# Overflow tiles of a routed expert layer moved ahead of its main tiles, into buffers of their own

**Profiler page.** The page is one execution under the profiler, slowest core; times in us unless marked ns, Lnnn a source line. Parts: engine busy times, 40 slices in busy tenths (PEclk is TensorE's granted clock), DMA queues, the critical chain, the costliest instruction groups (busy, mean ns, idle before and its releaser), DMA issues.

```text
span 647.0 us, 12719 instructions
## 1 busy us (share of the span) xinstructions
PE 503.4 (78%) x3181; PEld 361.2 (56%) x3181; DVE 287.3 (44%) x910; ACT 276.9 (43%) x695; POOL 394.8 (61%) x336
## 2 busy tenths in 40 slices
PE   6899999899998977168988887878888886777700
PEld 2456657466555644027877666766776664655600
DVE  3577888888878854301322322222222222233300
ACT  2587777768675742003433333333333332122100
POOL 1302235675858677752878787887787786754630
PEclk9999999999999988568989999998989989799755
DMA  9922455849476797636999999999999999999667
GB/s 287 336 59 84 130 176 161 249 153 274 165 226 212 206 302 250 230 115 170 204 247 263 230 275 244 265 247 267 231 252 258 264 239 249 238 236 260 116 121 155
DMA packets 93373, 139.84 MB, mean 216 GB/s; under 512 B 9488, under 2 KB 77328, under 8 KB 92816
## 3 DMA queue, kind: packets, MB, share of 16 engines
q1 hardware_dynamic: 62416, 88.11, 43.8%
q0 software_dynamic: 28752, 45.30, 35.2%
q10 hardware_dynamic: 2160, 5.90, 2.7%
HBM read 70.07 MB, written 73.40 MB: 222 GB/s over the span
## 4 chain that ended last, share of the span: by engine, by line
DMA 29%; PE 25%; issue 14%; DVE 11%; POOL 9%; DVEq 5%; ACT 3%; SPq 1%; POOLq 1%; ACTq 1%
DMA acc<-y,xt 13%; DMA xt<-rows 8%; PE psS L1107 6%; DMA out_dram<-y,xt 4%; POOL acc L523 4%; PE psS L921 4%; POOL rows L504 3%; DVE neg_max L692 3%; PE psS L939 2%; PE psM L998 2%; DMA out_dram<-acc 2%; PE psM L1098 2%; POOL out_dram L523 2%; DMA rows<-row_sb,slot_ix 2%; PE psS L925 2%
## 5 line engine op out<-in xcount | busy, mean ns | idle before, releaser
L523 POOL DMA_INDIRECT acc<-y,xt x114 | 176.9, 1552 | 63.4 <-issue 29.1
L1107 PE MATMUL psS<-xtT,w_sb 128*128 128x256 f32 (+1 forms) x712 | 160.2, 372 | 0.7 <-issue 0.4
L504 POOL DMA_INDIRECT rows<-row_sb,slot_ix x128 | 123.5, 965 | 44.6 <-issue 44.3
L1107 PEld LDWEIGHTS psS<-xtT,w_sb 128*128 128x128 f32 x712 | 124.9, 204 | 15.4 <-issue 3.2
L877 DVE TENSOR_TENSOR hid<-gate,psS 128x256 f32<-128x256 f32 (+1 forms) x89 | 34.1, 384 | 181.1 <-ACT gate L663 179.6
L1098 PE MATMUL psM<-consts_sb,xt 128*128 128x128 f32 x306 | 52.4, 288 | 57.1 <-DMA xt<-rows 56.8
L558 ACT ACTIVATE probs<-psS,neg_max 128x128 f32<-128x128 f32 (+1 forms) x256 | 84.8, 445 | 19.1 <-DVE neg_max L692 19.0
L648 ACT COPY xtT<-psM 128x512 f32<-128x512 f32 (+1 forms) x89 | 46.7, 526 | 104.9 <-PE psM L1098 103.7
L1098 PEld LDWEIGHTS psM<-consts_sb,xt 128*128 128x128 f32 x306 | 35.1, 144 | 83.6 <-DMA xt<-rows 58.3
L523 POOL DMA_INDIRECT out_dram<-y,xt x39 | 60.6, 1554 | 28.8 <-DVE y L883 17.2
L663 ACT ACTIVATE gate<-psS 128x256 f32<-128x256 f32 (+1 forms) x89 | 31.4, 353 | 108.2 <-PE psS L1107 95.7
(11 more groups left out here) (130 smaller groups left out, 579.3 us busy)
## 6 DMA issues: line engine op xcount, KB each, us to landing
w_sb<-wexpert SPq DMA_DIRECT2D x74, 384.0 KB, 5.3
rows<-zeros SPq DMA_DIRECT2D x64, 321.0 KB
xt<-rows SPq DMA_DIRECT2D x64, 321.0 KB, 4.5
w_sb<-wexpert ACTq DMA_DIRECT2D x15, 384.0 KB, 5.4
acc<-zeros SPq DMA_DIRECT2D x18, 256.0 KB
out_dram<-acc POOLq DMA_DIRECT2D x4, 1024.0 KB, 9.6
xt<-rows SPq DMA_DIRECT2D x25, 160.5 KB, 4.1
x_sb<-x SPq DMA_DIRECT2D x8, 256.0 KB, 3.3
```

Source lines behind the costliest of these rows:

```text
L504: nc.gpsimd.indirect_dma_start(rows, bass.IndirectOffsetOnAxis(ap=slot_ix[:, par, t, k:k + 1], axis=0), row_sb[:, par, t, :], None).then_i ...
L523: nc.gpsimd.indirect_dma_start(acc[ACC_OF[j]], bass.IndirectOffsetOnAxis(ap=xt[:, j, a, ID:ID + 1].bitcast(U32), axis=0), y[:, j, a, :], N ...
L1107: last = mm(psG[j % 2][:, gu * SLOTS:gu * SLOTS + nsub * P], w_sb[:, j, c * 2 * F + gu * F:c * 2 * F + (gu + 1) * F], xtT[:, j % 2, c, 0:n ...
```

**Timings so far.**

- time, median of 3 runs: 650.68 us (647.62 to 650.69)
- the profiled execution: its time / its span: 649.22 us / 647.0 us
- busy share of TensorE, VectorE, ScalarE, GpSimd: 78%, 44%, 43%, 61%
- chain that ended last: DMA, TensorE, issue: 29%, 25%, 14% of the span
- indirect adds, GpSimd L523, 114 into two accumulators and 39 into the output: 176.9 + 60.6 us
- indirect sends of rows, GpSimd L504, x128: 123.5 us
- weights of a tile, SyncE x74 and ScalarE x15, 384 KB each: 5.3 and 5.4 us to landing
- rows of a main tile x64, of an overflow tile x25: 4.5 and 4.1 us to landing

**Computes.**

```python
logits = x @ router_weight.T
probs = jax.nn.softmax(logits.astype(jnp.float32), axis=-1)
top_v, top_i = jax.lax.top_k(probs, TOP_K)          # TOP_K = 8, E = 64
comb = jnp.zeros((T, NUM_EXPERTS), dtype=probs.dtype)
comb = comb.at[jnp.arange(T)[:, None], top_i].add(top_v)
def body(acc, inputs):
    w_gu, w_d, c = inputs
    gate, up = jnp.split(x @ w_gu.T, 2, axis=-1)
    y = jax.nn.silu(gate) * up @ w_d.T
    return (acc + c[:, None] * y, None)
```

**Change tried.** Overflow tiles come first, with own row, weight and result buffers (`xt_o`, `w_o`, `y_o`, 8 each) and own semaphores. Their loads wait for all sent rows but those of the last batch. SyncE issues the main tiles' row loads after the last overflow load, and after the last sends. TensorE starts the main tiles when ScalarE and VectorE are through the overflow tiles; it no longer waits for the last sends ahead of its warm-up matmuls, which are 8 in place of 38. The first main add into each accumulator waits for the overflow adds to it. In the loop over overflow tiles, absent tiles are stepped over in pairs, not in eights. The width of an overflow tile is now a constant, `OW = 128`.

```diff
-WARM_START, WARM_ROTARY, WARM_STEP, WARM_ROOT, WARM_UNITS = 22, 10, 3, 24, 38
+WARM_START, WARM_ROTARY, WARM_STEP, WARM_ROOT, WARM_UNITS = 22, 10, 3, 24, 8
+PART = 2
...
+        w_o = sb("w_o", [P, NB, WCOLS])
+        xt_o = sb("xt_o", [OW, NB, ROW])
+        pcol_o = sb("pcol_o", [OW, NB])
+        y_o = sb("y_o", [OW, NB, D])
...
+        def run_over(eng, n_over, load=nothing, up=nothing, down=nothing):
             for m in range(NB):
+                over_tile(m, 0, m, n_over, eng, load, up, down)
             with eng.Fori(0, GROUPS) as group:
                 with eng.If(n_over > group * (SKIP * NB) + (NB - 2)):
                     with eng.Fori(0, SKIP) as k:
                         q = group * SKIP + k + 1
-                        with eng.If(n_over > q * NB - 2):
-                            for j in range(NB):
-                                extra(q * NB + j, q, j)
+                        for j0 in range(0, NB, PART):
+                            with eng.If(n_over > q * NB + (j0 - 2)):
+                                for j in range(j0, j0 + PART):
+                                    over_tile(q * NB + j, q, j, n_over, eng, load, up, down)
...
         def _(sp):
-                if isinstance(n, int) and n == 0:
-
-                    for p in range(2):
-                        for t in range(NT):
-                            sp.wait_ge(sent[p][t], B // 2 * TOPK * 16)
-                    sp.wait_ge(zero_stored, (2 * ((T + PAD) // PAD) + 1 + E) * 16)
+            for t in range(NT):
+                sp.wait_ge(sent[0][t], B // 2 * TOPK * 16)
+                sp.wait_ge(sent[1][t], (B // 2 - 1) * TOPK * 16)
+            sp.wait_ge(zero_stored, (2 * ((T + PAD) // PAD) + 1 + E) * 16)
+
+            def load_over(n, q, j, n_over):
+                own_weights = j in SP_LOADS or isinstance(n, int) and n < AHEAD
+                r0 = sp.value_load(table[0:1, bass.ds(n + OV_ROW, 1)], min_val=0, max_val=E * REGION - OW)
+                wait(sp, added_o[j], q * 16)
+                sp.dma_start(xt_o[:, j, :], rows[bass.ds(r0, OW), :]).then_inc(x_o_loaded[j], 16)
+                if own_weights:
+                    e = sp.value_load(table[0:1, bass.ds(n + OV_E, 1)], min_val=0, max_val=E - 1)
+                    wait(sp, down_o_ready, n - (NB - 1))
+                    load_over_weights(sp, e, j)
...
-            run_phase2(sp, load=load)
+            run_over(sp, over_count(sp), load=load_over)
+            for t in range(NT):
+                sp.wait_ge(sent[1][t], B // 2 * TOPK * 16)
+            run_main(sp, load=load)
...
         def _(pool):
+            def down_over(n, q, j):
+                pool.wait_ge(y_o_ready, n + 1)
+                back = LAST_ADD[j]
+                wait(pool, added_o[(j - back) % NB], (q + 1 if j >= back else q) * 16)
+                pool.sem_inc(pool_go, 1)
+                nc.gpsimd.indirect_dma_start(
+                    acc[ACC_OF[j]], bass.IndirectOffsetOnAxis(ap=xt_o[:, j, ID:ID + 1].bitcast(U32), axis=0),
+                    y_o[:, j, :], None, compute_op=ALU.add).then_inc(added_o[j], 16)
...
+                if isinstance(n, int) and n < 3:
+                    for j_o in range(NB):
+                        if ACC_OF[j_o] == ACC_OF[j]:
+                            with pool.If(n_over > j_o):
+                                pool.wait_ge(added_o[j_o], (n_over + (NB - 1 - j_o)) // NB * 16)
...
         def _(act):
+            run_over(act, over_count(act), load_over, up_over)
+            nc.scalar.activation(unused[:], ones[:], ACT.Silu).then_inc(over_done, 1)
+            run_main(act, load, up, down)
...
         def _(dve):
+            run_over(dve, over_count(dve), load_over, up_over, down_over)
+            dve.drain()
+            v.tensor_copy(over[:], over_start[:]).then_inc(over_done, 1)
+            run_main(dve, load, up, down)
...
         def _(pe):
-            pe.wait_ge(sent[1][0], B // 2 * TOPK * 16)
             keep_warm(WARM_UNITS)
...
-            run_phase2(pe, load, up, down)
+            run_over(pe, over_count(pe), load_over, up_over, down_over)
+            pe.wait_ge(over_done, 2)
+            run_main(pe, load, up, down)
```

More of the change, by code:

```diff
@@ L41 @@
 WCOLS = 2 * 2 * F + D
-OVER = max(min(k * ((T - SLOTS) // P), (T * TOPK - k * SLOTS + k * (P - 1)) // P) for k in range(1, E + 1))
+OW = 128
+OVER = max(min(k * ((T - SLOTS) // OW), (T * TOPK - k * SLOTS + k * (OW - 1)) // OW) for k in range(1, E + 1))
 NB = 8
@@ L206, in moe_block @@
         summed = [sem(f"summed{half}") for half in range(2)]
+        w_o_loaded = [sem(f"w_o_loaded{j}") for j in range(NB)]
+        x_o_loaded = [sem(f"x_o_loaded{j}") for j in range(NB)]
+        added_o = [sem(f"added_o{j}") for j in range(NB)]
+        xtT_o_in, xtT_o_ready, pcol_o_ready = sem("xtT_o_in"), sem("xtT_o_ready"), sem("pcol_o_ready")
+        gu_o_ready, gate_o_ready, hid_o_ready = sem("gu_o_ready"), sem("gate_o_ready"), sem("hid_o_ready")
+        down_o_ready, y_o_ready, over_done = sem("down_o_ready"), sem("y_o_ready"), sem("over_done")
+        pe_go = sem("pe_go")
         block = ctx.enter_context(nc.Block())
@@ L337, in run_phase1 @@
                 do(keep_odd, p, 5)
[L339 to L351, removed]
-            for m in range(NB):
-                main(m, 0, m)
-            with eng.Fori(1, E // NB) as q:
-                for j in range(NB):
[L357 to L373, removed]
@@ new lines, in over_tile @@
+        def over_tile(m, q, j, n_over, eng, load, up, down):
+            if load is not nothing and (not isinstance(m, int) or m < OVER):
+                with eng.If(n_over > m):
+                    load(m, q, j, n_over)
+            if up is not nothing and (not isinstance(m, int) or m >= 1):
+                with eng.If(n_over > m - 1):
+                    up(m - 1, q if j >= 1 else q - 1, (j - 1) % NB)
+            if down is not nothing and (not isinstance(m, int) or m >= 2):
+                with eng.If(n_over > m - 2):
+                    down(m - 2, q if j >= 2 else q - 1, (j - 2) % NB)
@@ L377, in run_phase2, with main_tile, run_main @@
                         q = group * SKIP + k + 1
-                        with eng.If(n_over > q * NB - 2):
-                            for j in range(NB):
-                                extra(q * NB + j, q, j)
-        def adds_before(q, j, nsub):
-            return q * (16 * NT) if nsub == NT else (q - E // NB) * 16 + E // NB * 16 * NT
+                        for j0 in range(0, NB, PART):
+                            with eng.If(n_over > q * NB + (j0 - 2)):
+                                for j in range(j0, j0 + PART):
+                                    over_tile(q * NB + j, q, j, n_over, eng, load, up, down)
+        def main_tile(m, q, j, load, up, down):
+            if not isinstance(m, int) or m < E:
+                load(m, q, j)
+            if not isinstance(m, int) or 1 <= m <= E:
+                up(m - 1, q if j >= 1 else q - 1, (j - 1) % NB)
+            if not isinstance(m, int) or 2 <= m:
+                down(m - 2, q if j >= 2 else q - 1, (j - 2) % NB)
+        def run_main(eng, load=nothing, up=nothing, down=nothing):
+            for m in range(NB):
+                main_tile(m, 0, m, load, up, down)
+            with eng.Fori(1, E // NB) as q:
+                for j in range(NB):
+                    main_tile(q * NB + j, q, j, load, up, down)
+            for m in range(E, E + 2):
+                main_tile(m, m // NB, m % NB, load, up, down)
         def rows_of(dram, r0, n):
@@ L391, in load_weights, with load_over_weights, over_count @@
             eng.dma_start(w_sb[:, j, :], wexpert[bass.ds(e * P, P), :]).then_inc(w_loaded[j], 16)
+        def load_over_weights(eng, e, j):
+            eng.dma_start(w_o[:, j, :], wexpert[bass.ds(e * P, P), :]).then_inc(w_o_loaded[j], 16)
+        def over_count(eng):
+            return eng.value_load(table[0:1, N_OVER:N_OVER + 1], min_val=0, max_val=OVER)
         @block.sync
@@ L435, in _ @@
             sp.wait_ge(table_ready, 1)
[L437 to L449, removed]
-                if isinstance(n, int) and n == 0:
-                    for p in range(2):
-                        for t in range(NT):
-                            sp.wait_ge(sent[p][t], B // 2 * TOPK * 16)
-                    sp.wait_ge(zero_stored, (2 * ((T + PAD) // PAD) + 1 + E) * 16)
-                wait(sp, added[j], adds_before(q, j, nsub))
-                sp.dma_start(xt[:, j, 0:nsub, :], rows_of(rows, r0, nsub)).then_inc(x_loaded[j], 16)
-                if own_weights:
-                    wait(sp, down_ready, n - (NB - 1))
-                    load_weights(sp, e, j)
@@ new lines, in load @@
+            def load(n, q, j):
+                r0 = sp.value_load(table[0:1, bass.ds(n + MAIN, 1)], min_val=0, max_val=E * REGION - SLOTS)
+                wait(sp, added[j], q * 16 * NT)
+                sp.dma_start(xt[:, j, :, :], rows_of(rows, r0, NT)).then_inc(x_loaded[j], 16)
```

(136 more changed lines are left out.)

**Predicted.** The prediction took transfers to bound the tile stage: start at 270, plus 68 overflow, plus 259 main, minus 8 filling, plus 30 tail gives 619 us of span; 3.7 more for the median gives 623 us, range 612 to 637.

**Effect.** The edit saved 0.81% of the run time.

The changed kernel takes 643.24 us (median of 12 runs, 640.23 to 649.46); the kernel before took 648.72 us beside it. The ratio is 0.9919, interval 0.9891 to 0.9946: faster by 0.8%, or 5.5 us, far less than forecast. The profiled span went from 647.0 to 643.8 us.

The account below looks back on a forecast made before the run.

Parts of the forecast that it names:

- That takes 20 us off the path.: Start of the tile stage: overflow loads start at about 270 us, not 289.71, while GpSimd still sends; 20 us gained.
- Eight buffers: Start of the overflow tiles: eight own buffers let eight tiles load and compute before GpSimd can add, near 288 us.
- The second gain is the filling of the main pipeline: Between overflow and main tiles: first main loads run under the last overflow adds; 8 us gained, an estimate.
- The code stepped over between the stages costs little, since GpSimd's adds lag behind.: Between overflow and main tiles: stepped-over code costs little, as GpSimd's adds lag behind; no size given.
- The stage lengths: Tile stage: work per tile hardly changes, so 64 main tiles take 259 us and 25 overflow tiles 68 us.
- That transfers bound these stages: Tile stage of the expert layer: transfers bound the kernel, with DMA share 1.00 in main and 0.88 in overflow tiles.
- The tail: After the last add, from 617 us on in the kernel before: merging the accumulators stays at 30 us.
- The way to a slower end: Overflow tiles: loads and sends crowd, clock low, 4 us per tile not 2.7, no filling hidden; 663 us; slower 0.04.

**Why the prediction was wrong.**

The way was right, faster, but the size was not: 619 us of span were forecast where before had 647, a gain of 28; the span fell by 3.2 us and the median by 5.5. Of the 24.8 us of span between the two, 17.4 are missing where the stages meet (a gain of 8 forecast, a loss of 9.4 measured), 6.4 at the start (20 against 13.6) and 4.1 in the overflow adds; 3.0 came back in the main adds and at the end.

**The main cause of the outcome.** The end follows GpSimd's 153 adds, 1.86 us apart where nothing holds them up. The early overflow tiles brought the first add from 303.15 to 289.51 us, 13.6 us; with the early start alone undone the kernel took 661.5 us where the kernel before took 651.5, about 15 us more than with it. Of these 13.6 us, 9.4 were given back in a pause of GpSimd between the last overflow add and the first main add (9.68 us where before it was 0.31). About half of the pause is the engines' walk over the code of absent tiles: with this walk alone shortened from 4.85 to 1.10 us on VectorE (one loop group in place of four) the pause fell to 4.58 us and the time to 639.0 us, ratio 0.9856 to the kernel before.

**"That takes 20 us off the path."** The forecast let the overflow loads start at 270 in place of 290 us and counted all of it. The mechanism was right, the term was mis-sized. The first tile load moved from 289.71 to 272.49 us, which is 17 us, but the path goes through GpSimd, which sends until 289.21 us. The prediction said that GpSimd cannot add before 288, and still counted the whole shift of the loads. What counted was that before, GpSimd idled 15.42 us ahead of its first add; only this could be won. The first overflow result was scaled at 285.77 us and waited 3.7 us for GpSimd to be through with the sends, which is about the difference between 17.2 and 13.6. Eight buffers did not bring eight finished tiles either: SyncE's first overflow row loads are 2.3 to 2.8 us apart (272.49, 274.81, 277.13, 279.91 us), and two results were scaled when the first add began.

**"The second gain is the filling of the main pipeline", 8 us.** This step failed: it turned into a loss of 9.4 us. The first main rows were to load under the last overflow adds, which was to save the time that the pipeline takes to fill. So they did, from 349.17 us; but TensorE was not waiting for them. It may start main tiles only on a signal from VectorE, which came at 356.27 us, and the first result came 9 us after that. From 360 to 370 us the DMA share was 0.30. Loading the main rows earlier, behind the first eight overflow tiles, did not close the pause (11.5 us) and made the kernel slower, 653.6 us, since those loads delayed overflow tiles.

**"The code stepped over between the stages costs little, since GpSimd's adds lag behind."** This is the step that hid the loss. The adds do lag: the last one's issue ended at 357.37 us, 6 us after the last result at 351.42. But walk, signal and first main tile together take 14 us (351.42 to 365.44), and so outlast the lag by 8.1 us; 1.6 us in GpSimd's own conditions make up the 9.7 us of pause. What is off the critical path by a margin must be weighed against that margin, in microseconds.

**The stage lengths**, 259 and 68 us, were to stay, and nearly did: they were read from the loads; by the adds the main stage went from 250.1 to 247.6 us and the overflow stage from 63.8 to 67.9. The 4 us of the latter I do not explain: it was 64.6 us with absent tiles stepped over in eights and 66.4 us with the short walk, so much of it may be scatter. That transfers bound these stages, as the forecast held, was not tested: in the main stage the DMA share (1.04 to 1.05) and GpSimd's adds (238 of 248 us) are both near full. The tail stayed, as forecast (25.9 and 26.1 us from the start of the merging).

**The way to a slower end** in the forecast, 4 us per overflow tile, did not come: 67.86 / 25 = 2.7 us.

**What is left of the pause** without the walk is a wait for the last overflow add to land. With all 25 overflow tiles written out and no walk at all the pause was 3.62 us, and nearly the same, 3.54 us, with both stages also in one pipeline. In both the first main result was ready 3.4 us before its add; the last overflow add, which goes into the same accumulator, landed 3.9 and 3.8 us after its start, and the first main add began 1.3 us after that. With the short walk it was the same, 4.8 and 1.3 us. In the changed kernel that add had landed at about 362.3 us, before the result at 365.44, so there the walk and the first main tile came last. It stays open what two different accumulators at this place would save, and why the overflow adds took 4 us longer.

**What to carry to other kernels.**

Measure an earlier start at the engine that sets the end, not at the first instruction that moves: here the loads moved by 17 us, the adds by 13.6. Where two stages that shared one pipeline are parted, price the seam from the last result of one to the first result of the next, with the code that is walked over between them, and compare it with the work that the slowest engine still has in hand. A loop bounded for the worst case costs its walk on every engine, and it counts when a signal is sent only behind it. Where two adds into one accumulator meet at the seam, the landing of the first is a floor under the pause.

**What the runs showed of the hardware.**

- An add is issued every 1.86 us (1.55 + 0.30) but the overflow tiles' adds land a median of 6.0 us after their start (3.6 to 8.6 us). The Trainium skill, "Perfetto Trace Analysis", DMA Instruction — SWDGE (GPSIMD), says that the reported span ends when the descriptors are written, not when the data has moved; the trace agrees, and an add that waits for another on the same accumulator must be priced by the landing: behind the last overflow add the first main add began 1.3 us after the landing, in three kernels.
- Behind the 5.64 us in which TensorE stood idle the granted clock was 0.54 from 358.5 to 361.8 us, near the lower of its two levels (1.2 of 2.4 GHz), and the first main tile's eight products with the gate and up weights took 3.41 us; over the second tile's it was 1.00, and they took 1.73 us. With only 0.81 us of idle there (all overflow tiles written out) the clock was 1.00 and the first eight took 1.97 us. With 1.83 us of idle (the walk alone shortened) it was 0.58 and they took 3.29 us; what decides between these was not settled.
- Row loads moved ahead in SyncE's queue were not free: 8 x 321 KB brought forward behind the eighth overflow tile, at a DMA share of 1.03, lengthened the overflow stage by 6.4 us; brought forward behind 20 written-out overflow tiles, with both stages in one pipeline, by 9.1 us against the written-out tiles alone.
